# The key-bias row in a PSUM bank, its constant added on ScalarE, and the g tiles rounded between the last exponentials and their high parts

### What is the reference?

```python
# x: (32, 256, 32, 32) fp32, w_in (768, 256), w_out (256, 256)
qkv = einsum('oc,bchw->bohw', w_in, x) + b_in[None, :, None, None]
q, k, v = split(qkv, 3, axis=1)
scores = einsum('bchw,bcHW->bhwHW', q, k).reshape(b, h, w, h * w) / sqrt(c)
attn = softmax(scores, axis=-1).reshape(b, h, w, h, w)
y = einsum('bhwHW,bcHW->bchw', attn, v)
out = einsum('oc,bchw->bohw', w_out, y) + b_out[None, :, None, None]
return out + x
```

### What does the change do?

The row of the key bias is kept transposed in SBUF in blocks of 32x32 and, once per image, transposed back into the upper half of the PSUM bank `mb` after half 0's subtractions have read it; the products read it there. The first image's products read the row in the bank that TensorE left it in. Four products of each image now stand ahead of the low parts of u and of half 1's maximum steps, the other four singly behind the last four steps. The addition of the constant goes from VectorE to ScalarE, before the last exponentials. ScalarE rounds the g tiles directly behind the last exponential, with the last two high parts between them. One product of the weights goes from VectorE to GpSimd at the start.

```diff
+        u_everywhere = mb[:, C:2 * C]
+        u_first = pv[1][:, 0:C]
...
+            def key_bias(b, par):
+                act.wait_ge(sk_step, KT * (b + 1))
+                nc.scalar.activation(sk[par][:], sk_sum[:], ACT.Identity, bias=cqk[:, 0:1]).then_inc(sk_ready, 1)
...
                     for th in range(HALVES):
                         round_tokens(b + 1, 1 - par, th)
+                    key_bias(b + 1, 1 - par)
                 for c in range(CHUNKS):
                     exp_chunk(h + 1, 1, c)
-                    if c > 0:
+                    if 0 < c < CHUNKS - 1 or (c > 0 and last):
                         round_p(h + 1, 1, c - 1)
-                round_p(h + 1, 1, CHUNKS - 1)
-                if not last:
+                if last:
+                    round_p(h + 1, 1, CHUNKS - 1)
+                else:
                     for t in range(GT):
                         round_g(b + 1, t)
+                        if t % 2 == 0:
+                            round_p(h + 1, 1, CHUNKS - 2 + t // 2)
...
-            def key_bias_step(b, kt, home=tok):
+            def spread_u_row(b):
+
+                dve.wait_ge(sub_done, CHUNKS * (HALVES * b + 1))
+                nc.vector.transpose(u_everywhere, u_row[:]).then_inc(u_row_moved, 1)
+
+            def key_bias_step(b, kt, home=tok, row=u_everywhere):
 
                 dve.wait_ge(tok_loaded, 16 * (b + 1))
+                if row is u_everywhere:
+                    dve.wait_ge(u_row_moved, b)
+                    dve.wait_ge(sk_ready, b)
                 wait(dve, sk_step, KT * b + kt)
                 nc.vector.scalar_tensor_tensor(
-                    out=products[:], in0=home[:, kt, :], scalar=1.0, in1=u_row[:],
+                    out=products[:], in0=home[:, kt, :], scalar=1.0, in1=row,
                     op0=ALU.mult, op1=ALU.mult, accum_out=sk_sum[:, kt:kt + 1]).then_inc(sk_step, 1)
-
-            def key_bias(b, par):
-                dve.wait_ge(sk_step, KT * (b + 1))
-                nc.vector.tensor_scalar(out=sk[par][:], in0=sk_sum[:], scalar1=cqk[:, 0:1], scalar2=None,
-                                        op0=ALU.add).then_inc(sk_ready, 1)
...
-            nc.vector.tensor_copy(u_row[:], pv[1][:, 0:C]).then_inc(u_row_ready, 1)
+            nc.vector.transpose(u_row[:], u_first).then_inc(u_row_ready, 1)
...
                 if not first:
                     denominators(h - 1)
+                if not last:
+                    spread_u_row(b)
+                if not first:
+                    if not last:
+                        for kt in range(KT // 2):
+                            key_bias_step(b + 1, kt)
+                    for cb in range(CB):
+                        split_u(h - 1, cb)
                 for kt in range(1, KT):
                     max_step_of(b, 1, kt)
-                    if not first and kt <= CB:
-                        split_u(h - 1, kt - 1)
-                    if not last and kt >= KT // 2:
-                        for n in range(2):
-                            key_bias_step(b + 1, 2 * (kt - KT // 2) + n)
-                if not last:
-                    key_bias(b + 1, 1 - par)
+                    if first:
+                        key_bias_step(b + 1, kt - 1)
+                        if kt == KT - 1:
+                            key_bias_step(b + 1, kt)
+                    elif not last and kt >= KT // 2:
+                        key_bias_step(b + 1, kt)
                 maximum_everywhere(h + 1)
```

More of the change, by code:

```diff
@@ L194, in attention_program @@
         sk_ready = sem("sk_ready")
+        u_row_moved = sem("u_row_moved")
         max_step = sem("max_step")
@@ L332, in _ @@
             split_x(0, 1)
+            pool.wait_ge(wout_loaded, 16)
+            pool.wait_ge(bv_loaded, 16)
+            nc.gpsimd.tensor_tensor(wb[:], wout[:], bv_row[:].unsqueeze(1).broadcast_to([P, CB, C]),
+                                    ALU.mult).then_inc(wb_ready, 1)
             def batch(b, par, first=False, last=False):
@@ L450, in _ @@
                     round_tokens(0, 0, t // 2, tok_first)
+            key_bias(0, 0)
             def batch(b, par, first=False, last=False):
@@ L671, in _ @@
             dve.wait_ge(u_row_full, 1)
-            nc.vector.tensor_copy(u_row[:], pv[1][:, 0:C]).then_inc(u_row_ready, 1)
+            nc.vector.transpose(u_row[:], u_first).then_inc(u_row_ready, 1)
             dve.wait_ge(w_cols_ready, 2)
-            dve.wait_ge(u_row_ready, 1)
-            for t in range(CB):
+            for t in range(GT):
                 split_g(0, t)
[L677 to L685, removed]
+                if t == CB - 1:
+                    for kt in range(KT // 2):
+                        key_bias_step(0, kt, tok_first, u_first)
+            for kt in range(KT // 2, KT):
+                key_bias_step(0, kt, tok_first, u_first)
             dve.wait_ge(wb_ready, 1)
@@ L958, in batch @@
                         pe.wait_ge(u_row_ready, 1)
+                        pe.wait_ge(sk_step, KT)
                         for c in range(CB):
```

### Where does the old version spend its time?

One profiled execution on the slowest core, in us unless ns is written; L12 is line 12 of the kernel. 1 busy time (PEld: TensorE's weight loads), 2 busy tenths in 40 slices (PEclk: granted clock), 3 DMA queues, 4 the chain that ended last, 5 costly groups with the idle time before them and its releaser, 6 DMA issues.

```text
span 2176.0 us, 27258 instructions
## 1 busy us (share of the span) xinstructions
PE 1842.7 (85%) x7732; PEld 1498.6 (69%) x7732; DVE 1775.1 (82%) x2987; ACT 1173.0 (54%) x1473; POOL 1601.0 (74%) x706
## 2 busy tenths in 40 slices
PE   9688988889888898888898888988889888898889
PEld 7466766667666677666776666866668666676667
DVE  7888877889778887788887888878788788887887
ACT  5455464554654555545555455565554655546544
POOL 3687787777867768677687776777867777778776
PEclk9799999999999999999999999999999999999999
DMA  3011111011110111101111011110111110111101
GB/s 104 21 39 59 48 58 45 23 58 48 58 58 10 58 58 48 58 10 58 58 48 58 17 51 58 48 58 28 41 58 48 58 42 26 58 48 58 57 11 39
DMA packets 69847, 102.90 MB, mean 47 GB/s; under 512 B 3328, under 2 KB 36480, under 8 KB 69760
## 3 DMA queue, kind: packets, MB, share of 16 engines
q1 hardware_dynamic: 68944, 101.85, 14.0%
q10 hardware_dynamic: 816, 0.27, 0.0%
HBM read 68.55 MB, written 33.55 MB: 47 GB/s over the span
## 4 chain that ended last, share of the span: by engine, by line
PE 51%; DVE 21%; issue 20%; ACT 7%; DVEq 1%; ACTq 1%; POOL 0%; POOLq 0%
PE ring L789 34%; PE pv L904 16%; DVE products L620 11%; DVE s L599 3%; ACT s L424 3%; ACT e_hi L431 2%; DVE g_lo L612 1%; DVE m L541 1%; DVE mx_t L527 1%; DVE mb L529 1%; DVE o L639 1%; ACT s L417 1%; ACT g_hi L402 1%; DVE mb L538 1%; DVE mx L522 1%
## 5 line engine op out<-in xcount | busy, mean ns | idle before, releaser
L299 POOL TENSOR_TENSOR e_lo<-s,e_hi 128x1024 fp32r<-128x1024 f32 x254 | 598.7, 2384 | 181.8 <-ACT e_hi L431 181.8
L424 ACT ACTIVATE s<-s 128x1024 f32<-128x1024 f32 x256 | 270.6, 1057 | 636.6 <-DVE s L599 632.4
L789 PE MATMUL ring<-x_hi,g_lo 128*128 128x512 f32 x1024 | 351.6, 427 | 282.4 <-DVE g_lo L612 282.4
L417 ACT ACTIVATE s<-ring,sk 128x512 f32<-128x512 f32 x512 | 352.8, 690 | 340.0 <-PE ring L789 336.5
L789 PEld LDWEIGHTS ring<-x_hi,g_lo 128*128 128x128 f32 x1024 | 209.6, 208 | 339.2 <-DVE g_lo L612 295.8
L620 DVE SCALAR_TENSOR_TENSOR products<-tok,u_row 128x256 f32<-128x256 f32 x248 | 431.2, 1739 | 4.5
L323 POOL TENSOR_TENSOR o<-o,res 128x1024 f32<-128x1024 f32 x63 | 151.8, 2410 | 345.0 <-DVE o L639 345.0
L904 PE MATMUL pv<-e_hi,xt_lo 128*128 128x512 f32 x1008 | 392.2, 389 | 0.0
L904 PE MATMUL pv<-e_hi,xt_hi 128*128 128x512 f32 x1008 | 392.1, 389 | 0.0
L904 PE MATMUL pv<-e_lo,xt_hi 128*128 128x512 f32 x1008 | 392.1, 389 | 0.0
L522 DVE TENSOR_TENSOR mx<-mx,s 128x512 f32<-128x512 f32 x384 | 267.1, 696 | 93.3 <-ACT s L417 90.5
(11 more groups left out here) (109 smaller groups left out, 2473.3 us busy)
## 6 DMA issues: line engine op xcount, KB each, us to landing
raw<-in_x SPq DMA_DIRECT2D x64, 512.0 KB, 5.4
out<-o SPq DMA_DIRECT2D x63, 512.0 KB, 2.8
tok<-in_x_tok SPq DMA_DIRECT2D x31, 1024.0 KB, 8.0
s<-in_x_tok SPq DMA_DIRECT2D x1, 1024.0 KB, 8.8
tok<-in_L_conv_w_in SPq DMA_DIRECT2D x1, 512.0 KB, 3.8
tok<-in_L_conv_w_out SPq DMA_DIRECT2D x1, 256.0 KB, 9.0
tok<-in_L_conv_w_in SPq DMA_DIRECT2D x1, 256.0 KB, 7.2
wout_t<-in_w_out_t SPq DMA_DIRECT2D x1, 256.0 KB, 7.4
```

Of the source, the lines that this page charges most:

```text
L299: nc.gpsimd.tensor_tensor(e["lo"][:, part, :], s[j][:, part, :], e["hi"][:, part, :].bitcast(F32), ALU.subtract).then_inc(e_lo, 1)
L417: nc.scalar.activation(s[j][:, kt, :], ring[score_slot(j, kt)][:], ACT.Identity, bias=sk[par][:, kt:kt + 1]).then_inc(scores_out, 1)
L424: nc.scalar.activation(s[j][:, part, :], s[j][:, part, :], ACT.Exp, scale=SCALE).then_inc(exp_done, 1)
L789: last = nc.tensor.matmul(dst, stationary(a, cb), moving(m_, cb), start=(i == 0), stop=(i == len(steps) - 1))
```

### What were the times without the change?

| | |
|---|---|
| time, median of 3 (range) | 2177.47 us (2176.94 to 2179.34) |
| the profiled execution: time, span | 2177.76 us, 2176.0 us |
| busy TensorE matmul | 1842.7 us (85%) |
| busy VectorE | 1775.1 us (82%) |
| busy GpSimd | 1601.0 us (74%) |
| busy ScalarE | 1173.0 us (54%) |
| granted TensorE clock, mean | 0.929 |
| share of the chain that ended last | PE 51%, DVE 21%, issue 20%, ACT 7% |

### Faster or slower?

Change in run time: -15.7%.

The changed kernel takes 1836.63 us (median of 4 runs, 1835.78 to 1837.31) against 2177.36 us; the ratio is 0.8433, 95% interval 0.8419 to 0.8448. That is 340.7 us, in the mean 11.0 us for each of the 31 images that follow another. The profiled execution's span is 1834.0 us, against 2176.0 us. Of these 342.0 us, 19.2 lie ahead of the second image, whose scores TensorE begins at 61.51 us instead of 80.75 us; the 30 images behind it gain 10.8 us each.

What follows compares the result with a forecast made beforehand. TensorE was taken to bound most of an image, idling once per image for the next g. Saving about 10.5 us for each of 31 images, 330 us, gave 1845 us, range 1805 to 1905.

Steps and rivals of the forecast that it cites:

- Products of about 0.42 us with the row in PSUM: VectorE's eight key-bias products per image, mean 1.74 us, should each take about 0.42 us, cutting some 10.5 us per image.
- The token load holds VectorE: VectorE finishes the denominators at 1052.8 but the tokens land at 1056.8; early products, u's low parts and maximum steps wait.
- 8.1 us earlier: Half 1's maximum steps and last products on VectorE should end at 1067.1, against some 1075.2 before.
- Rounding g ahead: Rounding g ahead of the last high parts was to add about 1 us.
- 1 to 2 us of TensorE's wait for g stay: Of TensorE's idle time per image, 9.1 us waiting for the next image's g, some 1 to 2 us should stay.
- the slow start: Behind the wait for g, TensorE's next 60 matmuls lose 2.5 us to a slower start; part of it should stay.
- If PSUM freed nothing: Four 2.5 us products behind the token load would delay u and the maxima: 7 us more per image, 2390 us; slower 0.03.
- GpSimd as a near second limit: After the saving, GpSimd, busy 1601 us, was expected to become a near second limit.

### Why was the prediction right, and what it missed?

The main cause of the gain is that the key-bias products no longer wait for GpSimd. With the row's operand moved to PSUM and nothing else changed, the kernel took 1880.4 us, 297 of the 341 us; with everything changed but the row, which stayed in SBUF, it took 2118.3 us, 59 us less than before. The total came nearer to the forecast than its sum deserved, as the fourth point shows.

- *Products of about 0.42 us with the row in PSUM, a cut of 10.5 us per image.* They had a mean of 0.416 us, with none above 0.43, and VectorE spent 328.1 us less on them, 10.6 per image. That GpSimd holds them was only inferred from two lengths; it is now shown: three products of the kernel before ended 0.28 to 0.29 us behind a GpSimd instruction, and in the kernel before with GpSimd's sums cut short the products' mean fell to 0.71 us though both operands stayed in SBUF. The Trainium skill, page "SBUF — State Buffer", section "Who interferes with whom", states that a VectorE instruction with two SBUF inputs contends with a GpSimd instruction that reads SBUF, and that the second to issue blocks until the first is done. The traces agree, with 2.52 us for a product beside GpSimd and 0.41 us without it.
- *The token load holds VectorE by about 4 us per image.* It did: 3.8 us in the image read, 116.7 us in 30 images. The maxima were forecast 8.1 us earlier behind the last scores; in two images they came 6.6 and 8.7 us earlier.
- *Rounding g ahead adds about 1 us per image.* With that order put back the kernel took 1863.6 us: 27.0 us, 0.9 per image.
- *1 to 2 us of TensorE's wait for g stay, and part of the slow start; 10.5 us saved per image.* TensorE's wait for g fell from 282.4 to 48.8 us, so that 1.6 us stayed per image. Saved were 11.0 us per image, by TensorE's account 7.5 of the wait for g, 1.4 of a wait for the scaled outputs (44.7 us in all) that the sum had left out, and 2.3 of the 2.5 us of slow start, less 0.2 of a new wait for u's low parts. So the sum's 330 us were 341, and its 1845 us were 1836.6. The sum itself was loose: its terms, 9.1 us of wait less the 1 to 2 that stay, and part of 2.5, come to 7.1 to 10.6 us, so that 10.5 is their upper end, and 31 times 10.5 is 325.5. Its 9.1 us was a mean over unlike waits, too: one of 20.9 us stood ahead of the second image, one of 2.9 us in the first, and the other 30 were 8.6 us each. That the total was met to 8 us is in part luck, since the wait left out made up for what the terms lacked.
- *If PSUM freed nothing: 7 us more per image, 2390 us.* This price was wrong. With the row in SBUF and all else changed the kernel took 2118.3 us, 1.9 us per image less than before. The 7 us come out only if all eight products stay long; in the image read the last three found GpSimd idle and took 0.41 us. The four early ones did make TensorE wait for u's low parts, 187.0 us in all, but its wait for g fell by 205.6 us and the one for the scaled outputs, 44.7 us, was gone.
- *GpSimd as a near second limit.* It was not met: with VectorE's order put back, and GpSimd's work the same, the kernel took 1771.1 us with TensorE busy for 99% of the span. In the changed kernel one GpSimd instruction per image, the residual, stands ahead of the token load, since the load is issued behind the store that waits for it.

What the prediction passed over is the move of the constant's addition to ScalarE. On VectorE it would have eaten part of the gain: with the row in PSUM alone it took 2.19 us on average, as GpSimd now held it in the products' place (one of 2.35 us ended 0.02 us behind a GpSimd instruction), and moving it as well took the kernel from 1880.4 to 1784.9 us. The same page and section of the Trainium skill count the operation, `tensor_scalar`, among those that can contend for the port pair shared with GpSimd, when its operands meet further conditions. The traces agree in the hold, 2.35 us beside GpSimd and 0.23 us beside an idle one; whether those conditions or its two SBUF inputs are the reason here, no run tells. The four products put early, on the other hand, took 65.5 us away again (1836.6 against 1771.1 us), as they stand behind the token load and ahead of the maxima. In single steps, from 2177.1 us: the row -296.7, the addition on ScalarE -95.5, ScalarE's order of g together with the first image's changes -13.8 (the second image's scores begin 2.8 us earlier by them, at 63.14 instead of 65.94 us), VectorE's order +65.5, which ends at the 1836.6 us measured. The steps depend on their order: the order of g was worth 27.0 us in the changed kernel.

### What carries over to other kernels?

Where one instruction's length jumps between two values in a trace, lay the other engines' timelines beside it: an end that follows another engine's end by a fixed time points to a wait inside the instruction, which no list of waits shows; shortening the other engine's work tests it. Moving one of two operands to PSUM can take such a wait away; then look at what comes behind it in the queue, small as it may be, since it inherits the collision. An instruction that waits for a load does not belong ahead of work that the critical path needs, even when the instruction itself has become cheap; and what stands ahead of that load in its queue is part of the wait.

### What was not expected of the hardware?

An addition of 128x8 elements on VectorE took 0.23 us beside an idle GpSimd and 2.35 us beside a busy one, nearly as long as a held product of 128x256 elements (2.52 us): the length of the wait was that of GpSimd's instruction, and not of the waiting one.

TensorE's clock did not follow the length of the idle time alone. In the run with the row in PSUM alone two idle times of 1.99 us, in two images, were followed by the two stretches of the first block; in the changed kernel an idle time of 2.20 us was followed by that of the second. Each time TensorE had run at a granted clock of 1.00 (2.4 GHz) until the idle time. The columns are: stretch, its length, busy time of TensorE, its weight loads, VectorE, ScalarE and GpSimd, each with its instructions, then the granted clock, the DMA share and GB/s.

```profile
1110.38:1112.30 1.92, 1.92 (x5) 1.53 (x6) 1.92 (x4) 1.19 (x3) 1.92 (x2) 0.52 0.00 0
1168.68:1170.60 1.92, 1.92 (x8) 1.61 (x9) 1.92 (x4) 1.41 (x4) 1.92 (x2) 1.00 0.00 0
```

```profile
1028.77:1030.00 1.23, 1.23 (x5) 1.05 (x6) 0.61 (x1) 1.23 (x3) 1.23 (x1) 1.00 0.00 0
```

0.52 lies near the lower level, 1.2 GHz. In the kernel before, the clock stood at 0.50 right behind a wait of 8.6 us. Over the whole span the granted clock was 0.929 before, 0.974 with the row in PSUM alone and 0.994 in the changed kernel, and TensorE's busy time fell with it (1842.7, 1803.7, 1772.8 us): a shorter wait paid twice. The Trainium skill, page "TensorE: Matmul & The Clock Gate", section "What's actually happening", gives the same two levels. Why one wait of 1.99 us lowered the clock and another did not, no run here settles.
